# Orders behind the outputs and at the turn, a paired embedding, and unread products in a two-layer transformer kernel

### What does this kernel compute?

```python
# attention of layer 2: 16 heads of 64, 64 anchors
emb = x @ W_emb.T
qk, v = split(emb)                       # (b, heads, n, 64) each
attn = softmax(qk @ W_anchor.T * SCALE)  # (b, heads, n, 64 anchors)
out = einsum('bhna,bhnd->bhad', attn, v) / attn.sum(over n)
out = einsum('bhna,bhad->bhnd', attn, out)
x = x + ga * (out @ W_out.T + b_out)
# feed-forward of layer 2, on h = modulated layer norm of x; the weights are -1, 0 or 1
h = silu(h @ w1.T * s1) * (h @ w2.T * s2)
h = gelu(h @ h1.T * t1)
h = gelu(h @ h2.T * t2)
x = x + gb * (h @ w3.T * s3)
```

### Which lines change?

It has five parts, all in the orders and the setup of the second layer and the start of the experts.

- Paired embedding: two heads per matmul, one in each half of the partitions, against a block-diagonal operand that is zeroed and then loaded.
- Unread products: matmuls whose output nobody reads, 16 ahead of the experts, 34 behind the embedding, and 6 in three places of the first batch.
- Orders at the turn: VectorE puts the next batch's second statistics, and the second group's residual and its statistics, later; TensorE does fewer `outputs` before the transposes of the normalised rows and more behind them, and transposes the second residual inside the gated layer.
- Rounded passes first: the gated layer's first three outputs and the layer that follows it take the rounded operand as soon as that is there, and the remainder later.
- Gathers of the next batch's rows inside the tile loop, and a new order behind the batch's last outputs (exponentials, residual, banks).

```diff
+                    sp.wait_ge(*dve_setup.done("pairs"))
+                    for i in range(2):
+                        half = slice(64 * i, 64 * i + 64)
...
+                        load(w_anchor[half, i, :], ins["w_anchor"], l_emb)
+                        load(w_out[half, :, i, :], ins["w_out"][:, i::2, :], l_emb)
...
-                    if more and t < T - 3:
+                    if more:
                         gather(b + 1, places[2 * t:2 * t + 2])
-                if more:
-                    gather(b + 1, places[2 * (T - 3):])
...
 # VectorE, at the turn
-                    for g in gs2:
-                        combine(b + 1, g)
+                    combine(b + 1, 0)
+                    combine(b + 1, 1, measured=False)
                 residual("A", 0, 1, b)
+                residual_stats(0, b)
                 if more:
                     normalized("L1a", 0, b + 1)
                 normalized("L1b", 0, b)
                 if more:
+                    dve.wait_ge(*dve_comb.now(1, b + 1))
+                    stats_of("L1a", 1, b + 1)
+                hT_ffn(0, b)
+
+                hidden(0, "ab", b, lambda: residual("A", 1, 1, b))
+                residual_stats(1, b)
+                if more:
                     normalized("L1a", 1, b + 1)
-                hT_ffn(0, b)
-                residual("A", 1, 1, b)
-
-                hidden(0, "ab", b)
                 normalized("L1b", 1, b)
...
-                hidden(1, "h2", b)
+                hidden(1, "h2", b, late=(lambda: residual("F", 0, ffn_bank(0, "y"), b),
+                                         lambda: neg_max(0, b + 1) if more else None))
...
 # TensorE
+            def unread_products(n, bank, x):
+                for _ in range(n):
+                    te.matmul(ps[:, bank, :], ones_r[:, :], x, start=True, stop=True)
+
+            pe.wait_ge(*loaded(m_w1, 0))
+            unread_products(16, 7, wbuf[:, 0, 0, 0, :])
             x_transposed(0)
...
-                    pe.wait_ge(*(dve_res.before(("F", 1), b) if b else dve_hTa.now(1, b)))
+                    pe.wait_ge(*(act_y.before(("F", 1), b) if b else dve_hTa.now(1, b)))
...
+            def first_layer(g, b, all_, midway=None):
...
+                pe.wait_ge(*dve_hT.now(("hi", g), b))
+                for k, c in outs[:3]:
+                    pe.wait_ge(*bank_read((g, k, c), b))
+                    rounded_pass(*operands(k, c), True, all_)
+                pe.wait_ge(*dve_hT.now(("lo", g), b))
+                for k, c in outs[:3]:
+                    remainder_pass(*operands(k, c), True).then_inc(*pe_ffn.raise_((g, k, c)))
+                if midway:
+                    midway()
...
+            def gated_hidden_layer(g, part, w, b, all_, midway=None):
...
+                for pair in ((0, 1), (2, 3)):
+                    for kc in cs:
+                        if pair[0] and kc == 2 and midway:
+                            midway()
+                        pe.wait_ge(*act_hi.now((g, kc), b))
+                        for o in pair:
+                            if kc == 0:
+                                pe.wait_ge(*bank_read((g, part, o), b))
+                            rounded_pass(*operands(kc, o), kc == 0, all_)
+                        if kc:
+                            remainders(kc - 1, pair)
+                    remainders(HC - 1, pair)
...
-            for h in range(H):
-                last = te.matmul(ps[:, 2 + h // 8, (h % 8) * A:(h % 8 + 1) * A],
-                                 w_emb[0:64, h * 128:(h + 1) * 128], w_oa[0:64, 0, 0:A], start=True, stop=True)
+            for p in range(H // 2):
+                last = te.matmul(ps[:, 2 + p // 4, (p % 4) * 128:(p % 4 + 1) * 128], w_emb[:, p * 128:(p + 1) * 128],
+                                 w_anchor[:, :, :].rearrange("p i a -> p (i a)"), start=True, stop=True)
...
+                last = te.matmul(ps[:, 4 + p // 2, (p % 2) * 256:(p % 2 + 1) * 256],
+                                 w_emb[:, (H // 2 + p) * 128:(H // 2 + p + 1) * 128],
+                                 w_out[:, p, :, :].rearrange("p i d -> p (i d)"), start=True, stop=True)
...
+            unread_products(34, 0, fh1[:, 0, 0:512])
...
                 h2_transposed(0, 0)
+                unread_products(6, 1, fh1[:, 0, 0:512])
                 logits(0, 0)
...
+                        if b == 0 and t in (2, 4):
...
+                            unread_products(6, 1, fh1[:, 0, 0:512])
...
                     residual_transposed("A", 0, 1, b)
-                    outputs(1, range(1, 7), b)
+                    outputs(1, range(1, 6), b)
                     h3_transposed(0, b)
-                    outputs(1, range(7, AC), b)
-                    residual_transposed("A", 1, 1, b)
+                    outputs(1, range(6, AC), b)
                     ffn(b, more, all_)
```

More of the change, by code:

```diff
@@ L385, in build @@
         dve_comb = Spans(sem("dve_comb"))
-        dve_hT = Events(sem("dve_hT"), [("ffn", 0), ("ffn", 1)])
+        dve_hT = Events(sem("dve_hT"), [(part, g) for g in gs2 for part in ("hi", "lo")])
         dve_hTa = Spans(sem("dve_hTa"))
@@ L418, in build @@
         FFN_BANKS = 6
+        OUT_BANKS = (7, 2)
         def ffn_bank(*job):
@@ L558, in _ @@
                 if j == LATE_LOADS:
-                    load(w_emb[:, :], ins["w_emb"], l_emb)
-                    load(w_oa[0:64, 0, 0:A], ins["w_anchor"], l_emb)
-                    load(w_oa[64:128, :, :], ins["w_out"], l_emb)
+                    sp.wait_ge(*dve_setup.done("pairs"))
+                    for i in range(2):
+                        half = slice(64 * i, 64 * i + 64)
+                        for m in range(2):
+                            load(w_emb[half, m * 1024:(m + 1) * 1024].rearrange("p (q d) -> p q d", d=128),
+                                 ins["w_emb"][64 * m:64 * m + 64].rearrange("p (h d) -> p h d", d=128)[:, i::2, :], l_emb)
+                        load(w_anchor[half, i, :], ins["w_anchor"], l_emb)
+                        load(w_out[half, :, i, :], ins["w_out"][:, i::2, :], l_emb)
             for b in bs:
@@ L691, in _ @@
                         modulate(3, 0)
-                    if more and t < T - 3:
+                    if more:
                         gather(b + 1, places[2 * t:2 * t + 2])
-                if more:
-                    gather(b + 1, places[2 * (T - 3):])
-                if more:
-                    for g in gs2:
+                for g in gs2:
+                    if more:
                         rstd1("L1a", g, b + 1)
-                for g in gs2:
                     rstd1("L1b", g, b)
@@ L958, in maxT_out, with exponential @@
                 copy(mTs[:, :], ps[:, 1, 0:128]).then_inc(*act_maxT.raise_(t))
+            def exponential(t, b):
+                act.wait_ge(*pe_shift.now(t, b))
+                if t >= 2:
+                    act.wait_ge(*pe_attnT.now((t - 2, 1), b))
+                else:
+                    act.wait_ge(*dve_split.before((1, "h2", 2 * t + 1), b))
+                e0 = 2 * (t % 2)
+                k0 = 2 + 2 * (t % 2)
+                if t < T - 1:
+                    sc.activation(ring[:, e0:e0 + 2, :], ps[:, k0:k0 + 2, :], ACT.Exp).then_inc(*act_exp.raise_(t))
+                else:
+                    for h in range(2):
+                        sc.activation(ring[:, e0 + h, :], ps[:, k0 + h, :], ACT.Exp)\
+                            .then_inc(*act_exp.raise_("last" if h else t))
             maxT_out(0, 0)
@@ L978, in _ @@
                         attnT_out(t - 2, b)
[L979 to L992, removed]
+                    if t < T and (t or b == 0):
+                        exponential(t, b)
                     if b == 0 and t == 0:
@@ L1553, in column_scale, with hidden @@
                 settle(b, v.tensor_tensor(srec[:, 2, c], srec[:, 2, c], srec[:, 0, c], ALU.mult))
-            def hidden(g, part, b, midway=None):
+            def hidden(g, part, b, midway=None, late=None):
                 if (g, part) in set_free:
@@ L1569, in hidden @@
                 for c in cs:
+                    if late and c >= HC // 2:
+                        late[c - HC // 2]()
                     dve.wait_ge(*act_ffn.now((g, part, c), b))
@@ L1580, in hidden @@
                             .then_inc(*dve_prod.raise_((g, c)))
+                        if c == 0 and midway:
+                            midway()
                         if c:
@@ L1619, in _ @@
                     combine(0, 2)
+                neg_max(2, b)
                 if b:
-                    residual("F", 1, ffn_bank(1, "y"), b - 1)
-                neg_max(2, b)
+                    residual("F", 1, 0, b - 1)
                 if b == 0:
@@ L1879, in first_product @@
                 for c in cs:
+                    if j == 0 and c == 1:
+                        x_transposed(1)
                     if j:
@@ L1905, in _ @@
                     first_product(j)
-                if j + 1 < NT:
+                if j and j + 1 < NT:
```

(62 more changed lines are left out.)

57 lines of the change are left out of this document (34 added, 23 removed).

### Where does the old version spend its time?

The page is one execution under the profiler, slowest core; times in us unless marked ns, Lnnn a source line. Parts: engine busy times, 40 slices in busy tenths (PEclk is TensorE's granted clock), DMA queues, the critical chain, the costliest instruction groups (busy, mean ns, idle before and its releaser), DMA issues.

```text
span 780.7 us, 9958 instructions
## 1 busy us (share of the span) xinstructions
PE 637.5 (82%) x2921; PEld 472.8 (61%) x2921; DVE 563.4 (72%) x1482; ACT 435.4 (56%) x1154; POOL 201.0 (26%) x197
## 2 busy tenths in 40 slices
PE   5765544029999999588979999899999889999897
PEld 2665444017888887455547866477666368665575
DVE  5894666836887774589786698877697876894763
ACT  3652413316777774256648567367576376575573
POOL 6465627710000001655312112304033102000100
PEclk9987765558999999599999999989999999999999
DMA  6451157576779962100000010000010000000000
GB/s 211 135 180 37 41 179 287 215 269 200 263 267 284 330 230 85 30 27 28 21 0 1 7 41 18 17 2 8 13 35 28 0 1 0 27 1 1 1 0 29
DMA packets 25783, 69.30 MB, mean 89 GB/s; under 512 B 5296, under 2 KB 8384, under 8 KB 24384
## 3 DMA queue, kind: packets, MB, share of 16 engines
q1 hardware_dynamic: 21632, 60.24, 22.6%
q0 software_dynamic: 4096, 8.40, 3.5%
HBM read 46.46 MB, written 22.16 MB: 88 GB/s over the span
## 4 chain that ended last, share of the span: by engine, by line
PE 56%; DVE 24%; issue 6%; ACT 5%; DMA 3%; another core or an unknown queue 2%; SPq 2%; POOL 1%; DVEq 0%; ACTq 0%
PE ps L1697 15%; PE ps L1699 8%; PE ps L1693 7%; PE ps L1701 6%; PE ps L1700 6%; PE ps L1955 5%; DVE stats L1054 3%; PE ps L1980 2%; DVE ring L1578 1%; ACT attnT L894 1%; DVE lsum L1525 1%; DVE cmat L1653 1%; DMA raw<-in_w 1%; PE ps L1943 1%
## 5 line engine op out<-in xcount | busy, mean ns | idle before, releaser
L650 POOL DMA_INDIRECT yb<-y_by_expert,ypos x64 | 65.3, 1020 | 261.6 <-DMA y_by_expert<-ysb 150.8
L1697 PE MATMUL ps<-hid,fh 128*128 128x512 f32 x256 | 102.2, 399 | 4.1 <-DVE hid L1562 4.1
L1699 PE MATMUL ps<-hid,fh 128*128 128x512 f32 x256 | 100.4, 392 | 0.0
L603 POOL DMA_INDIRECT rows_by_expert<-h,pos x64 | 66.3, 1035 | 46.3 <-DVE pos L1209 27.7
L894 ACT ACTIVATE attnT<-ps 128x128 f32<-128x128 f32 x256 | 67.7, 293 | 9.3 <-PE ps L1693 8.7
L1562 DVE TENSOR_TENSOR hid<-ring,hid 128x512 fp32r<-128x512 f32 x56 | 38.6, 689 | 39.5 <-ACT hid L929 38.0
L1697 PEld LDWEIGHTS ps<-hid,fh 128*128 128x128 f32 x256 | 48.1, 188 | 18.3 <-DVE hid L1562 8.4
L1980 PE MATMUL ps<-attnT,cmat 128*128 128x512 f32 x128 | 57.9, 600 | 0.0
L894 ACT ACTIVATION_READ_ACCUMULATOR attnT<-ps 128x1 f32 x256 | 55.9, 223 | 0.0
L1699 PEld LDWEIGHTS ps<-hid,fh 128*128 128x128 f32 x256 | 48.1, 188 | 9.8
L1424 DVE TENSOR_TENSOR hid<-ring,hid 128x512 fp32r<-128x512 f32 (+1 forms) x46 | 28.1, 610 | 27.5 <-ACT hid L721 27.5
(11 more groups left out here) (332 smaller groups left out, 1727.7 us busy)
## 6 DMA issues: line engine op xcount, KB each, us to landing
wbuf<-w_split SPq DMA_DIRECT2D x46, 512.0 KB, 5.6
w_split<-parts SPq DMA_DIRECT2D x4, 2048.0 KB
raw<-in_w SPq DMA_DIRECT2D x8, 512.0 KB, 8.3
xs<-rows_by_expert SPq DMA_DIRECT2D x16, 256.0 KB, 5.4
y_by_expert<-ysb SPq DMA_DIRECT2D x16, 256.0 KB, 4.4
ffn_raw<-in_ffn SPq DMA_DIRECT2D x1, 2816.0 KB
rows_by_expert<-zeros SPq DMA_DIRECT2D x9, 256.0 KB, 6.7
xa<-in_x SPq DMA_DIRECT2D x4, 512.0 KB, 5.2
```

The lines of the kernel that those rows point to most:

```text
L603: gp.indirect_dma_start(disp, bass.IndirectOffsetOnAxis(pos[:, b, k, t:t + 1].bitcast(U32), 0), h1[:, b % 2, t, :], None).then_inc(scatter ...
L650: gp.indirect_dma_start(yb[:, k, t, :], None, ydisp, bass.IndirectOffsetOnAxis(ypos[:, b, k, t:t + 1].bitcast(U32), 0))\
L1697: te.matmul(out_, w(0), x(0), start=first, stop=False)
L1699: return te.matmul(out_, w(0), x(1), start=False, stop=last_)
```

### How fast was the old version?

| | |
|---|---|
| time, median of 3 runs | 783.34 us (778.03 to 783.64) |
| the profiled execution's own time | 782.51 us |
| its span | 780.7 us |
| TensorE matmuls busy | 637.5 us (82%) |
| VectorE busy | 563.4 us (72%) |
| ScalarE busy | 435.4 us (56%) |
| GpSimd busy | 201.0 us (26%) |
| mean granted TensorE clock | 0.907 |
| chain that ended last | TensorE 56%, VectorE 24%, issue 6%, ScalarE 5%, DMA 3% |

### Faster or slower?

Change in run time: -2.1%.

The kernel became faster: 765.66 us (median of 10 runs, 756.92 to 775.77) against 781.36 us (median of 10, 771.53 to 783.64); the ratio is 0.9793 with a 95% interval of 0.9742 to 0.9845. That is 15.7 us, where 23 had been taken. Ratios here compare the undisturbed executions of two kernels alone, so they can differ a little from the quotient of two medians.

A forecast was written before the change was run, and what follows sets the result against it. TensorE was taken as the bound inside each second-layer batch, losing time in a few places. The terms 5 + 3.5 + 2 + 11 + 4 + 3 made 28.5 us, of which 23 were taken: 760 us, range 748 to 774.

The forecast's parts named there:

- The start of the gated layer: At the turn: normalised rows about 1.5 us sooner, gated layer starts 2.8 us sooner, four times, 11 us.
- the remaining orders: Gathers, gated passes and the last residual may together give 3 us.
- The deferred work: VectorE's deferred work returns inside the hidden layers; with standstills rarely closing wholly, 23 of 28.5 us are taken.
- The clock at the turn: Clock of 0.75 over the 8 us behind the turn costs 2 us; should go in two batches, 4 us.
- The start of the experts: Experts' first 10 us run at clock 0.50; unread products in the wait ahead bring back about 3.5 us.
- The embedding: Ahead of the second layer: half as many instructions on all 128 partitions, half of 10.25 us, about 5 us.
- everything behind it moves up with it: Embedding term: VectorE's copy and all later work start sooner by the about 5 us saved.
- The first batch's clock: Unread products fill the 7 us standstill before the first logits; the lifted clock gives perhaps 2 us.
- The feared case: 34 unread products stay at low clock, 14.6 us in a 7 us wait; about 793 us; slower given 0.05.

### Why was the prediction right on the whole, and wrong in several of its terms?

The measured 765.66 us (ratio 0.9793, interval 0.9742 to 0.9845) lies within the 748 to 774 us forecast, and the direction was right; the likeliest time, 760 us, was 6 us too low. Part of the hit is the width of the range and luck: by the traces the change itself gave 11.1 us of the 23 forecast, and 2.5 us more came in the profiled execution from a stretch ahead of the experts that belongs to no part of it.

**Main cause.** The gain is made at the three turns from attention to feed-forward that have a next batch. The distance from batch to batch, taken at the first product with the folded output weights, fell from 109.7, 110.8 and 111.1 us to 106.4, 106.2 and 106.1 us, 12.8 us in all. With the orders at the turn put back alone it was 109.5 us, so they carry 9.7 of the 12.8 us. Half of the gain can be had from the order of GpSimd's gathers: moved into the tile loop in the kernel before, with nothing else, they brought the distance to 108.4 us (6.4 us in all, of which some 2.4 us are the clock, which no longer fell at two of the turns) and the time to 0.9942 of before (0.9906 to 0.9979).

**The start of the gated layer, forecast 2.8 us sooner at four turns, 11 us.** Measured 3.4, 4.1, 5.0 and 1.1 us, 13.6 in all, some of it the clock's. The mechanism was partly wrong. Statistics moved behind the residual do save 1.5 us on VectorE, as forecast: with them alone put back the normalised rows came 1.5 us later. But 1.4 us more came from the gathers, which the prediction left among "the remaining orders": VectorE stood still for 1.1 to 1.4 us at each turn inside its scaling of the folded products when GpSimd issued gathers beside it. The last batch has neither, and gained only 1.1 us; what is left there of the change are the rounded passes and the order on TensorE. This step counted four equal turns where there are three and a small one.

**The deferred work, forecast as a general discount.** It has a size. Between the gated layer of the first group and that of the second the stretch grew from 13.8, 14.3, 13.7 and 13.7 us to 15.0 us at every turn, 4.5 us in all. VectorE now does the second residual, its statistics and two normalisations behind the first gated layer, and TensorE waits 1.37 us for the second group's normalised rows, a wait that wasn't there before. That is why the last batch gained nothing: 1.1 us sooner in, 1.3 us given back.

**The clock at the turn, forecast 4 us in two batches.** It did rise: the 8 us from the gated layer's start on ran at 1.00 in place of 0.75, and it was two batches, since the kernel before kept its clock at the first turn. But the term was too large. In the kernel before, the distance without the fall was 109.7 us, and with it 110.8 and 111.1 us: 1.1 and 1.4 us, 2.4 in both together. A second kernel shows the same within one execution. With the second statistics alone put back, TensorE waited 2.26 us at one turn and 2.27 at the next; the clock stayed at 1.00 at the first and fell to 0.57 over 4 us at the second, and the distance was 107.7 us against 109.4. So a fall costs 1.1 to 1.7 us, where 2 had been taken. Over the eight traces of all kernels the clock fell at 10 of the 12 turns with a wait of 2.15 to 2.82 us, and at none of the 12 with 0.72 to 1.40 us. This makes the parts of the change not additive: putting back the gathers alone or the statistics alone brings the wait to 2.15 and 2.27 us and, but for one turn, the clock down with it, and then costs nearly as much (109.3 and 109.4 us) as putting back all of the turn (109.5 us). Products of 512 columns follow each other at 0.43 us at the low level and 0.23 us at the high one. The Trainium skill, "TensorE: Matmul & The Clock Gate", section "What's actually happening", says that the array runs at one of two rates, 1.2 or 2.4 GHz by how busy it has been. An estimate from its rates is 0.427 and 0.213 us for 512 columns; the low pitch of this trace agrees, the high one lies a little above.

**The start of the experts, forecast 3.5 us gained.** This step failed. The 16 unread products ran at half speed themselves, took 6.5 us and held up the first transposes, which started 8.9 us behind the load of their rows in place of 5.5. What the clock returned (granted clock 0.84 in place of 0.50 over the same 10 us) was about what the delay cost; later the experts met a wait of 1.2 us for weights that the kernel before didn't have, and whose cause is open. The experts' phase took 134.2 us in place of 134.4. From the rows' load to the second layer's first folded product one trace without any unread products took 212.7 us, and the four with them 213.1 to 217.5; the scatter among alike kernels is over 4 us, so what they cost is not settled, only that they gained nothing. Products meant to fill a wait were put ahead of work that became ready before they ended.

**The embedding, forecast 5 us gained.** TensorE's time fell from 9.8 to 5.5 us, close to the forecast. The step that failed is "everything behind it moves up with it": behind the embedding the gathered rows come last. In the kernel without unread products the second layer's first transposes came 16.3 us behind the experts' end, in the kernel before 18.3, so pairing was worth 2.0 us on the path (3.1 against a kernel with neither unread products nor pairing, whose embedding met the low clock for longer). The changed kernel itself kept 0.7 of it (17.6 us): the last store of the experts' rows landed 3.2 us after its issue in place of 1.7, the first gather started that much later, and ScalarE waited 3.73 us for the rows. That late landing was there in all four traces with unread products and in none of the four without. Likely, but not shown, is that it comes from a 16 KB packet of the instruction queue, which started among the store's packets in the first four and after them in the others.

**The first batch's clock, forecast 2 us.** From the first logits to the first folded product the changed kernel took 49.8 us and three others with the same unread products 50.4 to 50.9; without them it was 50.7. No gain shows. The feared case, 34 unread products at the low clock that overrun their wait, didn't come either: they took 8.3 us, as the clock was high when they began, and TensorE still waited 3.5 us behind them.

**The remaining orders, forecast 3 us.** The stretch from the second group's gated layer to the next batch fell from 73.3 to 72.1 us, 3.4 us in all. It holds the gated hidden layers' new order and the orders behind the last outputs, which no run put back one by one. The gathers, counted in this term too, gave up to 4 us more at the turns without the clock's share, so the term was too small.

Taken together, the turns and what follows them were forecast at 18 us and gave 12.6, and the start, the embedding and the first clock were forecast at 10.5 us and lost 1.5 in the one pair of traces, where alike kernels differ by more. The discount from 28.5 to 23 us covered the first shortfall, not the second.

What released VectorE from its standstill beside the gathers stays open. The Trainium skill, "SBUF — State Buffer", section "SBUF: two separate sides", tells of a port pair that VectorE and GpSimd share by an exclusive lock, against VectorE's two-port modes or operations with two operands in SBUF. The trace doesn't bear that out as it stands: the operation held up reads one operand from PSUM and one from SBUF, and at the second turn it stood still from 493.08 us on, after GpSimd's last gather instruction had ended at 492.81. No run told this from a wait in the DMA.

### What carries over to other kernels?

Ahead of a sum over "the clock comes back and the wait goes", look for the last wait of the stage on each engine, also for a short one in the middle of an engine's own chain whose releaser is unnamed: here one line that moved six gathers on an engine that was mostly idle gave half of the turns' gain. Unread products belong only where they surely end before the next operand lands; at half speed they take twice as long. Work deferred behind a critical point has a deadline of its own; find who reads its result first. And before a difference of 1 or 2 us is put down to a part of a change, look whether it is there already ahead of the place where that part acts, and in the traces that lack it.

### What did the runs show of the hardware?

- The same wait of 2.26 and 2.27 us at two turns of one execution was followed once by a granted clock of 1.00 and once by 0.57 over 4 us; the difference was 1.7 us.
- VectorE's scaling operations stood still for 1.1 to 1.5 us when indirect gathers were issued beside them, at all 9 turns with such gathers and at none of the others.
- The store of the experts' last rows (128 KB) landed 1.7 us after its issue in four traces and 3.2 to 3.9 us after it in the four whose kernels had unread products on TensorE.
